# Attention of a transformer block with its queries and keys in three 16-bit parts, regrouped through DRAM

**Profile.** How to read it: one execution, slowest core, us unless ns; L and a number is a source line. 1 busy time by engine, 2 the same in 40 slices (tenths; PEclk the granted TensorE clock), 3 DMA queues, 4 the chain that set the end, 5 groups by cost and what they waited for, 6 DMA issues and landing times. The chain is left out here.

```text
span 699.1 us, 15667 instructions
## 1 busy us (share of the span) xinstructions
PE 584.3 (84%) x4085; PEld 411.1 (59%) x4086; DVE 499.2 (71%) x1492; ACT 444.8 (64%) x802; POOL 357.6 (51%) x580
## 2 busy tenths in 40 slices
PE   3778999999999999999865671369999999999930
PEld 2443555555555555555464561358888888888820
DVE  6977888788888888888117898948766666666627
ACT  2662888888888888887721684635555555555534
POOL 6120666666666666665517300046677777666420
PEclk9995999999999999999986555669999999999975
DMA  5100122222222222222287940011111111111149
GB/s 162 29 3 23 51 78 82 78 81 79 81 79 80 80 79 79 78 78 79 75 220 201 338 137 1 0 31 47 46 46 46 44 46 43 47 46 46 39 115 260
DMA packets 52885, 56.84 MB, mean 81 GB/s; under 512 B 8576, under 2 KB 34560, under 8 KB 52848
## 3 DMA queue, kind: packets, MB, share of 16 engines
q1 hardware_dynamic: 46144, 43.80, 22.1%
q0 software_dynamic: 4640, 9.38, 4.9%
q10 hardware_dynamic: 2064, 3.21, 1.8%
HBM read 24.97 MB, written 17.50 MB: 61 GB/s over the span
## 5 line engine op out<-in xcount | busy, mean ns | idle before, releaser
L451 DVE CUSTOM_DVE_ANT_0 b_unused<-b_max_ps,above 128x512 f32<-128x512 f32 (+2 forms) x384 | 186.0, 512 | 55.5 <-PE b_max_ps L478 50.3
L642 POOL TENSOR_SCALAR_AFFINE_SELECT b_probs<-b_probs 128x256 f32<-128x256 f32 (+1 forms) x320 | 109.3, 361 | 124.9 <-ACT b_probs L592 91.2
L592 ACT ACTIVATE b_probs<-b_ab_ps 128x1024 f32<-128x1024 f32 x128 | 131.1, 1027 | 25.0 <-PE b_ab_ps L506 22.9
L478 PE MATMUL b_max_ps<-k_bf,q_own 128*128 (+4 forms) x512 | 131.9, 314 | 6.4 <-DVE b_row_max L451 4.3
L1254 POOL DMA_INDIRECT d_h<-h_rows,src x71 | 69.0, 971 | 88.6 <-POOLq L675 66.2
L506 PE MATMUL b_ab_ps<-q_pack,b_k_own 128*128 128x512 f32 (+2 forms) x384 | 97.0, 361 | 0.6 <-ACT b_probs L592 0.6
L536 PE MATMUL b_o_ps<-b_probs,v_aug 128*32 128x512 f32 (+3 forms) x1024 | 95.5, 447 | 1.2 <-POOL b_probs L642 1.1
L1260 POOL DMA_INDIRECT y_rows<-d_y,dst x71 | 70.1, 988 | 46.8 <-DVE d_y L1428 43.2
L478 PEld LDWEIGHTS b_max_ps<-k_bf,q_own 128*128 128x128 bf16 x512 | 42.6, 98 | 83.9 <-DVE b_row_max L451 71.5
L1414 DVE TENSOR_TENSOR d_g<-d_silu,d_ps 128x512 f32<-128x512 f32 x71 | 48.8, 688 | 45.6 <-ACT d_silu L1363 28.7
L506 PEld LDWEIGHTS b_ab_ps<-q_pack,b_k_own 128*128 128x128 f32 x384 | 69.2, 194 | 13.4 <-issue 2.2
(11 more groups left out here) (213 smaller groups left out, 1111.3 us busy)
## 6 DMA issues: line engine op xcount, KB each, us to landing
sums<-out_T SPq DMA_DIRECT2D x32, 256.0 KB, 2.0
k_pack<-k_hi SPq DMA_DIRECT2D x64, 64.0 KB, 2.0
q_pack<-q_hi SPq DMA_DIRECT2D x64, 64.0 KB
w_lo<-in_w_T SPq DMA_DIRECT2D x4, 1024.0 KB, 9.3
a_x<-in_x SPq DMA_DIRECT2D x4, 512.0 KB, 8.6
q_own<-q_bf SPq DMA_DIRECT2D x128, 8.0 KB
k_pack<-k_lo SPq DMA_DIRECT2D x32, 64.0 KB, 1.9
q_pack<-q_lo SPq DMA_DIRECT2D x32, 64.0 KB
```

The lines of the kernel that those rows point to most:

```text
L451: last = nc.vector.tensor_tensor_reduce(unused[:, at, c:c + n], max_ps[at][:, c:c + n], above[:, L - n:L], 1.0, -LOWEST, ALU.add, ALU.max, ...
L478: last = nc.tensor.matmul(bank[:, c:c + 128 * (i + 1)], q_own[:, gv, j, i * 128:(i + 1) * 128], k_bf[:, bass.ds(bv * L, 128 * (i + 1))], s ...
L592: nc.scalar.activation(probs[:, g % 2, j // 2, 1024 * (j % 2):1024 * (j % 2 + 1)], ab_ps[:, 1024 * (j % 2):1024 * (j % 2 + 1)], ACT.Exp, s ...
L642: nc.gpsimd.affine_select(out=p, in_=p, pattern=pattern, compare_op=ALU.is_ge, fill=0.0, base=0, channel_multiplier=-1).then_inc(masked, 1)
```

**Old kernel.**

| | before |
|---|---|
| time, median of 3 runs | 698.86 us (698.09 to 699.15) |
| the profiled execution's own time | 700.99 us |
| span of the profile | 699.1 us |
| PE / PEld / DVE / ACT / POOL busy | 584.3 / 411.1 / 499.2 / 444.8 / 357.6 us |
| mean granted TensorE clock | 0.899 |
| DMA | 52,885 packets, 56.84 MB, mean 81 GB/s |

**Task.**

```python
# x is (8, 512, 128); 16 heads of 8 columns; mod = silu(c) @ wmod gives sa, ca, ga, sb, cb, gb
def _L0_attn_ref(x, W_qkv, b_qkv, W_out, b_out):
    qkv = x @ W_qkv + b_qkv
    q, k, v = jnp.split(qkv, 3, axis=-1)
    q = q.reshape(Bx, Lx, H, DK).transpose(0, 2, 1, 3)
    k = k.reshape(Bx, Lx, H, DK).transpose(0, 2, 1, 3)
    v = v.reshape(Bx, Lx, H, DK).transpose(0, 2, 1, 3)
    scores = jnp.einsum('bhqd,bhkd->bhqk', q, k) / np.sqrt(DK)
    causal = jnp.tril(jnp.ones((Lx, Lx), dtype=bool))
    scores = jnp.where(causal[None, None], scores, -jnp.inf)
    attn = jax.nn.softmax(scores, axis=-1)
    out = jnp.einsum('bhqk,bhkd->bhqd', attn, v)
    out = out.transpose(0, 2, 1, 3).reshape(Bx, Lx, Dx)
    return out @ W_out + b_out

h = _layernorm(x, axis=-1) * (1 + ca) + sa
x = x + ga * _L0_attn_ref(h, L0_attn_W_qkv, L0_attn_b_qkv, L0_attn_W_out, L0_attn_b_out)
h = _layernorm(x, axis=-1) * (1 + cb) + sb
x = x + gb * _L0_ffn_ref(h, L0_ffn_gate_w, L0_ffn_w1, L0_ffn_w2, L0_ffn_w3)   # 8 experts, top 2
```

**Change tried.** Queries and keys are kept as three 16-bit parts (`pieces`: a high part, a middle and a low one, the rest subtracted by VectorE in float32; the low parts by VectorE one batch later, the middle ones by ScalarE). The columns of the weights are reordered, so that a head's rows stand apart in strides. For each batch six DMAs write the parts to the DRAM tensors `k_rows` and `q_rows` (each part twice, for the six products), and four DMAs a unit read them back as rows that belong to one head: `k_own` (48 rows of parts and a row of ones for a head, the rows of other heads zero) and `q_pack` (two heads in one tile, with a row for the negated maximum). The same `k_own` and `q_pack` now feed the fills of the maxima as well. The masked copies of keys by GpSimd and ScalarE, `q_own`, `q_bf` and `k_bf` are gone; the exact scores are matmuls of 16-bit operands; the maxima of a unit are turned by one transpose in place of four. The packs are read three units ahead. Batches 0 to 2 are stored in the projection, 3 ahead of attention, 4 to 7 in its first four units. The order of the parts of a unit on TensorE is new, and so are the order of a few steps at the start of the projection, and of ScalarE's last two steps in a unit.

```diff
+PIECES = 6
+KROWS = PIECES * DK
+QROWS = KROWS + 1
...
-def load_own_queries(sp, keep, b, g):
-
-    for j in range(HG):
-        rows = slice(S_ROW * g + DK * j, S_ROW * g + DK * (j + 1))
-        sp.dma_start(keep["q_own"][rows, g, j, :], keep["q_bf"][rows, bass.ds(b * L, L)]).then_inc(keep["q_own_in"][g], 16)
-
-
-def load_pack(sp, keep, b, g):
-
-    par, src, cols = g % 2, slice(S_ROW * g, S_ROW * (g + 1)), bass.ds(b * L, L)
-    for slot, piece in ((1, "k_hi"), (2, "k_lo"), (3, "k_hi")):
-        sp.dma_start(keep["k_pack"][S_ROW * slot:S_ROW * (slot + 1), par, :], keep[piece][src, cols]).then_inc(keep["k_in"][par], 16)
-    for slot, piece in ((1, "q_hi"), (2, "q_hi"), (3, "q_lo")):
-        sp.dma_start(keep["q_pack"][S_ROW * slot:S_ROW * (slot + 1), par, :].bitcast(F32), keep[piece][src, cols])\
-            .then_inc(keep["q_in"][par], 16)
+def load_packs(sp, keep, b, g):
+
+    cols, landed = bass.ds(b * L, L), keep["packs_in"][g]
+    for odd in range(2):
+        start, heads = QROWS * odd, slice(HG * g + odd, HG * (g + 1), 2)
+        sp.dma_start(keep["k_own"][start:start + KROWS, g, odd:HG:2, :], keep["k_rows"][:, heads, cols]).then_inc(landed, 16)
+        sp.dma_start(keep["q_pack"][start:start + QROWS, g, :, :], keep["q_rows"][:, heads, cols]).then_inc(landed, 16)
+
+
+STORED_EARLY, STORES = 3, 6
+
+
+def store_pieces(sp, keep, b):
+
+    cols, done = slice(b * L, (b + 1) * L), keep["stored"][min(b, 2)]
+    pairs = ((slice(0, 1), slice(1, 3)), (slice(1, 2), slice(1, 3)), (slice(0, 3, 2), slice(0, 2)))
+    for n, both in enumerate(pairs):
+        for which, rows in enumerate((keep["k_rows"], keep["q_rows"][0:KROWS])):
+            slots = rows.rearrange("(s r) h t -> (r h) s t", r=DK)
+            sp.dma_start(slots[:, 2 * n:2 * n + 2, cols],
+                         keep["pieces"][:, which, both[which], cols].broadcast_to([128, 2, L])).then_inc(done, 16)
...
+        hi, mid, lo = ([keep["pieces"][:, which, at, :] for which, at in places]
+                       for places in (((0, 0), (1, 1)), ((0, 1), (1, 2)), ((0, 2), (1, 0))))
+        rest, wqk, wqk_done = sb("rest", [128, 2, 2, L]), sb("wqk", [128, 2, D]), sem("wqk_done")
...
-            pool.dma_start(keep["head_mask"][:], io["head_mask"]).then_inc(set_in, 16)
-            pool.dma_start(one_rows[:], io["one_rows"]).then_inc(set_in, 16)
             pool.dma_start(keep["above"][:, L - 128:L], io["above"]).then_inc(set_in, 16)
-            nc.gpsimd.memset(keep["q_own"][:].bitcast(F32), 0.0)
-            nc.gpsimd.memset(keep["q_pack"][:].bitcast(F32), 0.0)
+            nc.gpsimd.memset(keep["q_pack"][:].rearrange("p g j n -> p (g j n)").bitcast(F32), 0.0).then_inc(rows_set, 1)
+            nc.gpsimd.memset(one_rows[:], 1.0).then_inc(rows_set, 1)
             for part, value in ((slice(0, DK), 0.0), (slice(DK, 2 * DK), 1.0), (slice(2 * DK, 32), 0.0)):
                 nc.gpsimd.memset(v_aug[:, :, :, :, part].rearrange("p a t j d -> p (a t j) d"), value)
-            nc.gpsimd.memset(keep["k_pack"][:], 0.0).then_inc(zeroed, 1)
-            pool.wait_ge(set_in, 48)
-            pool.wait_ge(zeroed, 1)
-            nc.gpsimd.tensor_scalar(keep["k_pack"][:].rearrange("p a n -> p (a n)"),
-                                    keep["k_pack"][:].rearrange("p a n -> p (a n)"), one_rows[:], None, ALU.add)\
-                .then_inc(packs_set, 1)
             nc.gpsimd.memset(keep["above"][:, 0:L - 128], 0.0)
+            pool.wait_ge(w_in, 48)
+            nc.gpsimd.tensor_copy(wqk[:].rearrange("c w (r h) -> c w r h", r=DK),
+                                  wqkv[:, 0:2 * D].rearrange("c (w h r) -> c w r h", w=2, r=DK)).then_inc(wqk_done, 1)
+            pool.wait_ge(set_in, 16)
             nc.gpsimd.tensor_copy(keep["above_bf"][:], keep["above"][:, L - 128:L])
-            pool.wait_ge(w_in, 48)
             nc.gpsimd.tensor_copy(keep["ident_bf"][:], ident[:])
-            with pool.Fori(0, NB) as b:
-                pool.wait_ge(hi_done, b * 2 + 1)
-                nc.gpsimd.tensor_copy(q_bf[:, bass.ds(b * L, L)], q_hi[:, bass.ds(b * L, L)]).then_inc(q_bf_done, 1)
...
-            sp.wait_ge(q_bf_done, 1)
-            load_own_queries(sp, keep, 0, 0)
-            sp.wait_ge(lo_done, 1)
-            load_pack(sp, keep, 0, 0)
-            for g in range(1, G):
-                load_own_queries(sp, keep, 0, g)
+                if i == 1:
+                    sp.wait_ge(c_in, 32)
+                sp.dma_start(x[:, tiles, :], io["x"][:, tiles, :]).then_inc(x_in[min(i, 2)], 16)
+            sp.wait_ge(rows_set, 3)
+            sp.dma_start(keep["q_rows"][KROWS, :, :], keep["q_pack"][0:H, :, :, :]).then_inc(rows_in, 16)
+            for odd in range(2):
+                row = QROWS * odd + KROWS
+                sp.dma_start(keep["k_own"][row:row + 1, :, odd:HG:2, :], one_rows[:]).then_inc(rows_in, 16)
+            for b in range(STORED_EARLY):
+                sp.wait_ge(lo_done, 2 * b + 2)
+                store_pieces(sp, keep, b)
+                if b == 1:
+                    sp.wait_ge(rows_in, 48)
+                    sp.wait_ge(keep["stored"][0], 16 * STORES)
+                    for g in range(G):
+                        load_packs(sp, keep, 0, g)
...
-                act.wait_ge(q_done, b + 1)
-                nc.scalar.activation(q_hi[:, cols].bitcast(F32R), q_ps[par][:], ACT.Identity,
-                                     bias=bias_qk[:, 0:1]).then_inc(hi_done, 1)
-                act.wait_ge(k_done, b + 1)
-                nc.scalar.activation(k_hi[:, cols].bitcast(F32R), k_ps[par][:], ACT.Identity,
-                                     bias=bias_qk[:, 1:2]).then_inc(hi_done, 1)
+                for which, (done, acc) in enumerate(((k_done, k_ps), (q_done, q_ps))):
+                    act.wait_ge(done, b + 1)
+                    nc.scalar.activation(hi[which][:, cols], acc[par][:], ACT.Identity,
+                                         bias=bias_qk[:, 1 - which:2 - which]).then_inc(hi_done, 1)
                 if b in (1, 3):
                     square_root(b // 2 + 2)
                 if b + 2 < NB:
                     modulate(b + 2)
-                act.wait_ge(hi_done, 2 * b + 2)
-                nc.scalar.activation(k_bf[:, cols], k_hi[:, cols], ACT.Copy)
                 act.wait_ge(v_done, b + 1)
                 nc.scalar.activation(v_all[:, TB * b:TB * (b + 1), :].rearrange("p t c -> p (t c)"), v_ps[par][:],
                                      ACT.Copy).then_inc(v_copied, 1)
+                for which in range(2):
+                    act.wait_ge(rest_done, 2 * b + which + 1)
+                    nc.scalar.activation(mid[which][:, cols], rest[:, par, which, :], ACT.Copy).then_inc(mid_done, 1)
...
-                dve.wait_ge(hi_done, 2 * b + 1)
-                nc.vector.scalar_tensor_tensor(q_lo[:, cols].bitcast(F32R), q_ps[par][:], bias_qk[:, 0:1],
-                                               q_hi[:, cols], ALU.add, ALU.subtract)
-                dve.wait_ge(hi_done, 2 * b + 2)
-                nc.vector.scalar_tensor_tensor(k_lo[:, cols].bitcast(F32R), k_ps[par][:], bias_qk[:, 1:2],
-                                               k_hi[:, cols], ALU.add, ALU.subtract).then_inc(lo_done, 1)
-
+                if b >= 2:
+                    dve.wait_ge(lo_done, 2 * b - 2)
+                for which, acc in enumerate((k_ps, q_ps)):
+                    dve.wait_ge(hi_done, 2 * b + which + 1)
+                    nc.vector.scalar_tensor_tensor(rest[:, par, which, :], acc[par][:], bias_qk[:, 1 - which:2 - which],
+                                                   hi[which][:, cols], ALU.add, ALU.subtract).then_inc(rest_done, 1)
+
+            def low_parts(b):
+                for which in range(2):
+                    dve.wait_ge(mid_done, 2 * b + which + 1)
+                    nc.vector.tensor_tensor(lo[which][:, b * L:(b + 1) * L], rest[:, b % 2, which, :],
+                                            mid[which][:, b * L:(b + 1) * L], ALU.subtract).then_inc(lo_done, 1)
+
+            nc.vector.memset(keep["k_own"][:].rearrange("p g j n -> p (g j n)").bitcast(F32), 0.0).then_inc(rows_set, 1)
...
+                if b:
+                    low_parts(b - 1)
+            low_parts(NB - 1)
...
-                    pe.wait_ge(lo_done, b - 1)
+                    pe.wait_ge(rest_done, b * 2 - 2)
                     pe.wait_ge(v_copied, b - 1)
-                nc.tensor.matmul(q_ps[par][:], wqkv[:, 0:D], hT[:, par, :], start=True, stop=True).then_inc(q_done, 1)
...
-SLOT_ORDER = "a0 f t f a1 f w0 f c0 c1 f w1 f a2 f w2 f a3 f w3 f c2 c3".split()
+SLOT_ORDER = "a0 f a1 f t w0 f f c0 c1 w1 f f a2 f w2 f a3 f c2 c3 w3 f".split()
...
-                sp.dma_start(q_pack[0:S_ROW:DK, g % 2, :].bitcast(F32), neg_max[:, g % 2, :]).then_inc(q_in[g % 2], 16)
+                sp.dma_start(q_pack[KROWS:2 * QROWS:QROWS, g, :, :], neg_max[:, g % 2, :]).then_inc(max_in[g], 16)
 
             def send_sums(b, g, u):
```

(130 more changed lines are left out.)

8 lines of the change are left out of this document (2 added, 6 removed).

**Predicted.** The prediction took TensorE's fixed order to bound the kernel from 66 to about 340 us; -31 us in attention's units and +9 us of costs at the start made -22 us, so 676 us, with a range from 660 to 693 us.

**Outcome.** New time over old: 0.9694, so faster.

The changed kernel takes 677.52 us (676.95 to 678.24, four runs) against 699.0 us for the kernel before on the same chip: a ratio of 0.9694, 95% interval 0.9677 to 0.9711, or 21.5 us less. The spans of the two profiles differ by 23.0 us (699.1 and 676.1).

The account below looks back on a forecast made before the run.

Parts of the forecast that it names:

- -31 us in attention's units: Attention: a unit falls to 7.75 us, 1.05 us less, over some 30 units, for -31 us.
- +9 us of new cost at the start: Projection and attention's start: +4 us for VectorE's low parts, +3 us for queued loads and stores, +2 us for early stores.
- The strongest case against it: Attention: start 15 us later, first units 2 us longer each, units staying 8.6 us; about 712 us; slower 0.09.
- about 1.0 us of the 1.5 us of weight loads is exposed: TensorE in a unit: 16 loads shorter by 0.094 us make 1.5 us, about 1.0 of it counted as exposed.
- Transposes are worth 0.3 us a unit: TensorE in a unit: three of four transposes of 272 ns go, worth 0.3 us with the wait around them.
- TensorE alone would come to about 7.4 us, VectorE's hand-over makes it 7.75: Attention's unit: TensorE's list about 7.4 us, VectorE 7.1 us; handing two banks back and forth makes it 7.75 us.
- 1.05 us each: Attention's units: each was to get 1.05 us shorter, at 7.75 us a unit.
- That ScalarE and GpSimd do not limit: Attention's units: the masked key copies leave ScalarE and GpSimd, so neither limits; no size of its own.
- 4 for VectorE: Projection: the low parts add about 1.2 us a batch to VectorE, priced at +4 us in all.
- 3 for the queue's loads and stores: Before attention: 16 loads and 18 stores at 0.57 us of issue or more in one queue, +3 us.
- The stores of 1.5 MB beside the first units: Attention's first units: stores of 1.5 MB in each share queues with the row of maxima scores wait for, +2 us.

**Why the prediction came out right, and which of its terms did not.**

The forecast was 676 us, from -31 us in attention's units and +9 us of new cost at the start; the kernel took 677.5 us, 21.5 us less than before. The main cause was named rightly and is shown: the shorter list of TensorE. With the 16-bit scores, the single transpose and the new order all undone together, the masked copies still away, a unit went from 8.13 to 8.70 us (8.78 before) and the time from 677.5 to 697.7 us. But that the sum came within 1.5 us was luck. Attention's units gave 23.8 us between the sends of the first and the last sums, not 31, and the new cost up to the first sums was 2.1 us, not 9: two errors of 7 us that cancel. The strongest case against it, a start 15 us later and units of 8.6 us, did not come: the first fill was 3.2 us later and a unit took 8.13 us.

**The step that failed: "about 1.0 us of the 1.5 us of weight loads is exposed".** Float32 operands put back alone made a unit longer by 0.32 us (time 688.8 us). The loads did shrink by 94 ns each, 16 in a unit, 1.5 us in all; four fifths of that never reached the unit. The two timelines show it. The first fence is the kernel with float32 scores, the second the changed kernel, each a fill, a group of scores and the next fill:

```profile
203.29 0.39 PE L501 MATMUL b_max_ps<-k_own,q_pack 128*128 128x512 bf16 x1
203.29 0.65 PEld L525 LDWEIGHTS b_ab_ps<-b_wide_q,b_wide_k 128*128 128x128 f32 x3
203.33 0.81 PE L525 MATMUL b_ab_ps<-b_wide_q,b_wide_k 128*128 128x512 f32 x3
...
203.99 0.39 PE L501 MATMUL b_max_ps<-k_own,q_pack 128*128 128x384 bf16 x2
```

```profile
199.86 0.38 PE L500 MATMUL b_max_ps<-k_own,q_pack 128*128 128x512 bf16 x1
199.87 0.53 PEld L524 LDWEIGHTS b_ab_ps<-q_pack,k_own 128*128 128x128 bf16 x3
200.08 0.60 PE L524 MATMUL b_ab_ps<-q_pack,k_own 128*128 128x512 bf16 x3
...
200.51 0.38 PE L500 MATMUL b_max_ps<-k_own,q_pack 128*128 128x384 bf16 x2
```

The group of scores alone seems 0.23 us shorter (203.33 to 203.99 against 200.08 to 200.51). Counted from the fill ahead, where the first of its loads begins, the pair takes 0.70 us against 0.65. The load runs beside the matmul before it (its row begins with that of the fill), and 0.05 us of three loads' 0.28 shows. For the two matmuls of the third keys it is 0.07, again counted from the fill ahead (203.99 to 204.59 against 198.16 to 198.69). One group in a unit shows nothing: from the two masked fills to the fill behind the group both kernels take 1.29 us (201.11 to 202.40 against 203.47 to 204.76), and there the changed kernel waits for VectorE, so that a shorter load only makes the wait longer. The Trainium skill, on its page "TensorE: Matmul & The Clock Gate", says in its section "Step-by-step: what each phase is for" that TensorE's queue can pull weight loads ahead of matmuls in flight, and in its section "Weight-path perf modes — Fast Weight Load (FWL) and DoubleRow" that 128 columns of weights which are not float32 load about twice as fast. The trace agrees with both: 191 against 97 ns, and a PEld row that begins with the fill of the part before.

**"Transposes are worth 0.3 us a unit" held.** Four in place of one, with ScalarE's negation over 512 in place of 128 columns, cost 0.33 us a unit and 10.8 us of time (688.3 us). The part behind the transposes starts 0.53 us after the first of four and 0.20 us after a single one, so TensorE's own list holds the whole 0.33. Three instructions gave as much as the sixteen shorter loads, whose sum is far larger.

**"TensorE alone would come to about 7.4 us, VectorE's hand-over makes it 7.75" was too low.** With VectorE's maxima taken over 64 keys only, a unit still took 7.81 us (one run); with the whole of them 8.13. So the hand-over costs 0.32 us, as forecast (0.35), and it sits on a list that takes 0.4 us more than the 7.4 estimated. In the rows 0.30 of it stands in one stretch: from the two masked fills to the third fill behind them TensorE takes 1.29 us, and 0.99 with the short maxima. The 23 intervals of the loop gained 15.1 us where 1.05 us each would have been 24.

**That ScalarE and GpSimd do not limit** held: with copies of the same size put back a unit stayed at 8.13 us and the time was 679.2 us.

**The start was priced at +9 us and cost +2.1.** The first fill of attention comes at 52.75 us, 3.2 us later than at 49.53 before. The first fence is the kernel before, the second the changed one:

```profile
49.53 0.34 PEld L478 LDWEIGHTS b_max_ps<-k_bf,q_own 128*128 128x128 bf16 x3 [1.67 <-issue]
```

```profile
42.49 0.32 SPq L69 DMA_DIRECT2D q_pack<-q_rows  x1
...
49.97 2.49 DVE L261 TENSOR_TENSOR pieces<-a_rest,pieces 128x512 bf16<-128x512 f32 x4
...
52.75 0.14 PEld L500 LDWEIGHTS b_max_ps<-k_own,q_pack 128*128 128x128 bf16 x2 [5.07 <-issue]
```

The reordered first steps of the projection hid a part of what it had to do more. Again first the kernel before, then the changed one:

```profile
7.96 0.21 ACT L160 ACTIVATE a_csil<-a_c_T 128x8 f32<-128x8 f32 x1 [2.84 <-DMA a_wmod<-in_wmod]
...
10.98 0.21 DVE L249 COPY mod<-a_ps 128x48 f32<-128x48 f32 x1 [1.48 <-PE a_ps L274]
...
13.19 2.14 DVE L234 TENSOR_SCALAR a_norm<-a_x,a_mean_var,a_root 128x128 f32<-128x128 f32 x8
```

```profile
5.86 0.21 ACT L172 ACTIVATE a_csil<-a_c_T 128x8 f32<-128x8 f32 x1 [0.56 <-DMA a_wmod<-in_wmod]
...
9.07 1.12 DVE L245 TENSOR_SCALAR a_norm<-a_x,a_mean_var,a_root 128x128 f32<-128x128 f32 x4
```

The loads of `c_T` and `wmod` land earlier, since three of the four loads of x now wait for them, and ScalarE's first step starts 2.1 us sooner. VectorE now takes the roots of the first tiles (from 8.02 us) before it copies the modulation; before, it stood waiting for that until 10.98 us. The first normalization so begins 4.1 us sooner. The prediction gave this no term. From there to the first fill the projection takes 43.7 us against 36.3, 7.3 us more. That is close to the 7 forecast, but not made up as forecast (4 for VectorE, 3 for the queue's loads and stores): the last of the 16 loads of packs is issued at 42.49 us, ten us ahead of the first fill, at 0.32 to 0.37 us each and not 0.57, and the last work ahead of that fill is VectorE's low parts, until 52.46 us; ScalarE ends at 50.72. So the queue's 3 us are not seen, and the added work of VectorE and ScalarE cost more than 4. That the reordering gives the 4.1 us was read from the rows and not tried by itself. The stores of 1.5 MB beside the first units, priced at +2 us, cost nothing to be seen: the three intervals up to the loop's first send take 24.5 us, 8.17 each, against 8.13 in the loop, with the DMA engines 73% busy at 240 GB/s:

```profile
70.00:105.00 35.00, 33.86 (x266) 14.41 (x264) 29.56 (x112) 24.91 (x38) 14.21 (x43) 0.97 0.73 240
```

**The last units gained 6.5 us, of which the forecast had 4 to 5.** The five intervals from the loop's last send to the last of all took 37.9 us before and 31.4 in the changed kernel; at 1.05 us a unit the forecast makes that 4 to 5 us, at the measured 0.66 about 3. With the 16-bit scores, the single transpose and the new order all undone they took 33.9 us, so 2.5 of the 6.5 went away, and with ScalarE's and GpSimd's copies put back 31.9, another 0.5. The rest is left to something that the prediction had not seen. In the kernel before, the queue must see the sums landed before it loads the denominators, and only behind that does it load the keys of the next unit. In the loop that load follows a send of sums by 0.57 us (199.13 to 199.70), here by 2.49, and ScalarE waits for it:

```profile
322.02 0.34 SPq L405 DMA_DIRECT2D sums<-out_T  x1
324.10 0.36 SPq L427 DMA_DIRECT2D den<-sums  x1
...
324.51 0.56 SPq L71 DMA_DIRECT2D k_pack<-k_hi  x1
...
328.82 1.34 ACT L579 ACTIVATE b_k_own<-k_pack,head_mask 128x512 fp32r<-128x512 f32 x2 [2.18 <-DMA k_pack<-k_hi]
...
333.10 1.01 PE L491 MATMUL b_c_ps<-ident,b_row_max 128*4 128x128 f32 x4 [1.17 <-ACT b_probs L597]
```

Packs that are read three units ahead are there long before. Behind the wait the clock fell. TensorE stood idle for 0.59 us ahead of 331.21 and 1.17 us ahead of 333.10, and from 334 to 336 us its granted clock was 0.50, the lower of its two levels (1.2 against 2.4 GHz):

```profile
334.00:336.00 2.00, 2.00 (x12) 0.77 (x11) 0.37 (x1) 1.59 (x2) 0.66 (x2) 0.50 0.43 108
```

In the changed kernel it was 1.00 in all of this stretch (305 to 331 us), and so it was with the three edits undone together (314 to 349 us), where the packs were still read three units ahead. No run undid the early reading of packs alone, so these 3.5 us are argued and not shown.

**What to carry to other kernels.**

In a stream of matmuls like this one the weight loads are mostly hidden: price a faster load by the distance from one part to the next, counted from the matmul ahead (here 0.05 to 0.07 us a group), not by the sum of PEld. Small serial steps on the engine that limits, such as four transposes in place of one, were paid in full here. When a sum is right, check its terms all the same: here a unit gained over a third less than forecast (0.66 us against 1.05), and a cheaper start and an unseen wait near the end made up for it.

**What the runs showed of the hardware that was not expected.**

- 1.5 us less of weight loads in a unit (16 of 191 ns to 16 of 97 ns) moved the unit by 0.32 us.
- Three transposes fewer, of some 0.11 us each in the stream, moved it by 0.33 us; the shorter negation beside them had no part in it.
- 14.6 us more on ScalarE and 24.4 us more on GpSimd in every 100 us left the unit at 8.13 us, although ScalarE was then 86% busy.
- The DMA engines at 73% and 240 GB/s, with the row of maxima in the same queue as 1.5 MB of stores a unit, cost under 0.1 us a unit (8.17 against 8.13).
- A wait of TensorE near the end of attention was followed by the lower clock level for a while: 0.59 and 1.17 us idle, then a granted clock of 0.50 from 334 to 336 us, where the changed kernel, without the wait, kept 1.00.
